# Rotary attention with even and odd features in tiles of their own: q and k projected once, k for the kept positions, high halves on ScalarE

### What does this kernel compute?

```python
q, k, v = proj(Wq, bq), proj(Wk, bk), proj(Wv, bv)     # 16 heads of 32
def _apply_rope(x, sin, cos):
    x1, x2 = (x[..., 0::2], x[..., 1::2])
    return jnp.concatenate([x1 * cos - x2 * sin, x1 * sin + x2 * cos], axis=-1)
q, k = _apply_rope(q, sin, cos), _apply_rope(k, sin, cos)
...
# softmax over the kept keys, times v, output projection Wo, bias bo
```

### Which lines change?

The weights' rows are ordered so that a tile holds the even features of all eight heads of a unit and another the odd ones. Each is projected once, and VectorE multiplies each by cos and by sin and combines them. k is projected from the 180 kept positions, which are gathered for v already. A unit's preparation is four products in the first four slots of a step instead of eight in eight slots, ScalarE makes the high halves, GpSimd's first four slots are unrolled, and a unit is stored whole, with 24 loads of 16 partitions into the stacks.

```diff
+    n_parts = prepare.get("parts", HU)
+    preparing = lambda step, i: step < U and prepare["per_head"] and (n_parts == HU or (isinstance(i, int) and 2 * i < n_parts))
...
             for step in range(U + 2):
-                if not (on(step - 2) or (preparing(step) and "gpsimd" in prepare)):
-                    continue
-                with pool.Fori(0, HU // 2) as i:
-                    for j in range(2):
-                        slot(step, i, j)
+                if "gpsimd" in prepare:
+                    for i in range(2):
+                        for j in range(2):
+                            slot(step, i, j)
+                if on(step - 2):
+                    with pool.Fori(2 if "gpsimd" in prepare else 0, HU // 2) as i:
+                        for j in range(2):
+                            slot(step, i, j)
...
-    DH, H, HU, NQK = 32, 16, 8, 4 * D
+    DH, H, HU, NQK = 32, 16, 8, 2 * D
...
-        def tensor(pe, u, i, order, n, bank):
+        WIDTH = (S, KEYS)
+
+        def tensor(pe, u, i, j, n, bank):
 
             b, g = divmod(u, 2)
             pe.wait_ge(core.part_free, n + 1)
-            product(nc, bank[:], lambda p, c: w[p][:, ds(i * 2 * P + c * NQK + g * 2 * D + order * P, P)],
-                    lambda p, c: (core.xt_hi, core.xt_lo)[p][:, c * TOK + b * S:c * TOK + (b + 1) * S]
+            at = (g * 4 + i * 2 + j) * P
+            source = (lambda p, c: (core.xt_hi, core.xt_lo)[p][:, c * TOK + b * S:c * TOK + (b + 1) * S]) if i == 0 else (
+                lambda p, c: kept[p][:, (c * NB + b) * KEYS:(c * NB + b + 1) * KEYS])
+            product(nc, bank[:, 0:WIDTH[i]], lambda p, c: w[p][:, c * NQK + at:c * NQK + at + P], source
                     ).then_inc(core.part_full, 1)
...
-            tile = i + 4 * u
+            kind, n_cols = 2 * u + i, WIDTH[i]
+            bias = bias_qk[:, u % 2 * 4 + i * 2 + j:u % 2 * 4 + i * 2 + j + 1]
+            cos, sin = rope[i]
+            if kind:
+                dve.wait_ge(rotated_done, 2 * kind)
             dve.wait_ge(core.part_full, n + 1)
-            nc.vector.scalar_tensor_tensor(turned[order][:], bank[:], bias_qk[:, ds(i * 2 + u % 2 * 8 + order, 1)],
-                                           rope[order][:], ALU.add, ALU.mult).then_inc(core.part_free, 1)
-            if order == 0:
+            nc.vector.scalar_tensor_tensor(by_cos[j][:, 0:n_cols], bank[:, 0:n_cols], bias, cos[:], ALU.add, ALU.mult
+                                           ).then_inc(turned, 1)
+            nc.vector.scalar_tensor_tensor(by_sin[j][:, 0:n_cols], bank[:, 0:n_cols], bias, sin[:], ALU.add, ALU.mult
+                                           ).then_inc(core.part_free, 1)
+            if j == 0:
                 return
+            dve.wait_ge(turned, n + 1)
             dve.wait_ge(core.part_free, n + 2)
-            dve.wait_ge(lo_done, tile + 1)
-            nc.vector.tensor_tensor(rotated[:], turned[0][:], turned[1][:], ALU.add).then_inc(rotated_done, 1)
-            if u >= 1:
-                dve.wait_ge(stored, 64 * (u - 1) + (32 if isinstance(i, int) else 64))
-            dve.wait_ge(rotated_done, tile + 1)
-            nc.vector.tensor_copy(part[0][:, ds(i * S, S)], rotated[:]).then_inc(hi_done, 1)
...
+            if kind:
+                dve.wait_ge(lo_done, 2 * kind)
+            nc.vector.tensor_tensor(rotated[0][:, 0:n_cols], by_cos[0][:, 0:n_cols], by_sin[1][:, 0:n_cols], ALU.subtract
+                                    ).then_inc(rotated_done, 1)
+            nc.vector.tensor_tensor(rotated[1][:, 0:n_cols], by_sin[0][:, 0:n_cols], by_cos[1][:, 0:n_cols], ALU.add
+                                    ).then_inc(rotated_done, 1)
...
+        def scalar(act, u, i, j, n, bank):
+            if j == 0:
+                return
+            if u:
+                act.wait_ge(stored, 64 * u)
+            for x in range(2):
+                act.wait_ge(rotated_done, 2 * (2 * u + i) + x + 1)
+                nc.scalar.copy(halves_of(i, x, 0), rotated[x][:, 0:WIDTH[i]]).then_inc(hi_done, 1)
...
         def sync(sp, u, half):
-            sp.wait_ge(lo_done, 4 * u + 2 * (half + 1) + 1)
-            parts_to_stacks(core, part, (scratch_hi, scratch_lo), stored, load, sp, u, half)
+            if half == 0:
+                sp.wait_ge(lo_done, 4 * (u + 1))
+                for i, scratch in enumerate((q_scratch, k_scratch)):
+                    for n in range(2):
+                        sp.dma_start(scratch[n][u].rearrange("(x p) n -> p x n", p=P),
+                                     part[i][n][:].rearrange("p (x n) -> p x n", x=2)).then_inc(stored, 16)
+                sp.wait_ge(stored, 64 * (u + 1))
+            if u >= 2:
+                sp.wait_ge(core.scores_done, core.heads_scored(u - 2, half))
+            heads = slice(half * HU // 2, (half + 1) * HU // 2)
+            for n, (qp, kp) in enumerate(((0, 0), (1, 0), (0, 1))):
+                for x in range(2):
+                    rows = slice(x * P + half * P // 2, x * P + (half + 1) * P // 2)
+                    for stack, scratch, p in ((q_stack, q_scratch, qp), (k_stack, k_scratch, kp)):
+                        sp.dma_start(stack[u % 2][32 * n + 16 * x:32 * n + 16 * x + 16, :].rearrange("r (h n) -> r h n", h=HU)[:, heads, :],
+                                     scratch[p][u, rows, :].rearrange("(h r) n -> r h n", r=16)
+                                     ).then_inc(core.prepared[u % 2][half], 16)
...
-                  dict(per_head=True, loads=9, tensor=tensor, scalar=lambda *_: None, vector=vector, gpsimd=gpsimd, sync=sync),
+                  dict(per_head=True, parts=4, loads=12, tensor=tensor, scalar=scalar, vector=vector, gpsimd=gpsimd, sync=sync),
```

More of the change, by code:

```diff
@@ L284, in attention @@
     on = lambda u: 0 <= u < U
-    preparing = lambda step: step < U and prepare["per_head"]
+    n_parts = prepare.get("parts", HU)
+    preparing = lambda step, i: step < U and prepare["per_head"] and (n_parts == HU or (isinstance(i, int) and 2 * i < n_parts))
+    core.parts_before_finish = lambda u: 1 + n_parts * min(u + 3, U) + (2 if u + 3 < U else 0)
     halves = lambda n: (range(0, (n + 1) // 2), range((n + 1) // 2, n))
@@ L369, in slot @@
                         max_scores(m, h, ring_use(m, h, half), group_halves[part])
-                    if part == 0 and preparing(step):
-                        prepare["tensor"](pe, step, i, j, HU * step + h, part_bank)
+                    if part == 0 and preparing(step, i):
+                        prepare["tensor"](pe, step, i, j, n_parts * step + h, part_bank)
                 if on(c) and not (c == 0 and isinstance(h, int) and h == 0):
@@ L424, in slot @@
                     exps(step - 2, h, j, tile_halves[0])
-                if preparing(step):
-                    prepare["scalar"](act, step, i, j, HU * step + h, part_bank)
+                if preparing(step, i):
+                    prepare["scalar"](act, step, i, j, n_parts * step + h, part_bank)
                 if on(step - 2):
@@ L430, in _ @@
             for step in range(U + 2):
-                if not (on(step - 2) or preparing(step)):
+                if not (on(step - 2) or preparing(step, 0)):
                     continue
@@ L438, in _ @@
                     slot(step, 1, j)
-                with act.Fori(2, HU // 2) as i:
-                    for j in range(2):
-                        slot(step, i, j)
+                if on(step - 2) or n_parts == HU:
+                    with act.Fori(2, HU // 2) as i:
+                        for j in range(2):
+                            slot(step, i, j)
             finish["scalar"](act, U - 1)
@@ L484, in slot @@
                     maxima(m, h, ring_use(m, h, half), group_halves[0])
-                if preparing(step):
-                    prepare["vector"](dve, step, i, j, HU * step + h, part_bank)
+                if preparing(step, i):
+                    prepare["vector"](dve, step, i, j, n_parts * step + h, part_bank)
                 if on(m):
@@ L535, in slot @@
                                             ALU.subtract).then_inc(lo_done, 1)
-                if preparing(step) and "gpsimd" in prepare:
+                if preparing(step, i) and "gpsimd" in prepare:
                     prepare["gpsimd"](pool, step, i, j)
             for step in range(U + 2):
-                if not (on(step - 2) or (preparing(step) and "gpsimd" in prepare)):
-                    continue
-                with pool.Fori(0, HU // 2) as i:
-                    for j in range(2):
-                        slot(step, i, j)
+                if "gpsimd" in prepare:
[4 more added lines that the diff above has]
+                    with pool.Fori(2 if "gpsimd" in prepare else 0, HU // 2) as i:
+                        for j in range(2):
+                            slot(step, i, j)
         @block.sync
@@ L588, in tensor @@
         pe.wait_ge(core.o_done, cfg.HU * (u + 1) + 2)
```

(77 more changed lines are left out.)

### What does the profiler show before the change?

How to read it: one execution, slowest core, us unless ns; L and a number is a source line. 1 busy time by engine, 2 the same in 40 slices (tenths; PEclk the granted TensorE clock), 3 DMA queues, 4 the chain that set the end, 5 groups by cost and what they waited for, 6 DMA issues and landing times. The chain is left out here.

```text
span 3349.1 us, 47963 instructions
## 1 busy us (share of the span) xinstructions
PE 2562.2 (77%) x16590; PEld 1288.4 (38%) x16590; DVE 1691.1 (50%) x2951; ACT 757.6 (23%) x1251; POOL 675.9 (20%) x340
## 2 busy tenths in 40 slices
PE   1788884078707974788874999919999999999996
PEld 0355552025503432344442444414444444444442
DVE  3455564567557765465666222264344443434433
ACT  2132232213324543021222222211111111111111
POOL 0043342126600000154441222211010111101000
PEclk9899996579958986999976999959999999999998
DMA  4221111442030002111101000021101101000001
GB/s 152 64 65 48 49 33 38 163 95 58 1 150 1 0 0 88 49 49 44 39 27 51 1 0 0 1 75 38 38 0 38 38 0 38 2 36 0 0 0 50
DMA packets 98666, 135.46 MB, mean 40 GB/s; under 512 B 23152, under 2 KB 70384, under 8 KB 95472
## 3 DMA queue, kind: packets, MB, share of 16 engines
q1 hardware_dynamic: 96240, 125.44, 11.9%
q0 software_dynamic: 2304, 8.39, 0.7%
HBM read 104.10 MB, written 29.36 MB: 40 GB/s over the span
## 5 line engine op out<-in xcount | busy, mean ns | idle before, releaser
L569 PE MATMUL bank<-xt_hi,w 128*128 x2048 | 632.3, 386 | 95.1 <-POOL w L1677 95.1
L534 POOL TENSOR_TENSOR p_lo<-p_exp,p_hi 128x1280 f16<-128x1280 f32 (+2 forms) x160 | 433.0, 2706 | 721.8 <-DVE p_hi L454 721.8
L569 PE MATMUL bank<-xt_lo,w 128*128 x1024 | 395.1, 386 | 0.0
L1604 DVE SCALAR_TENSOR_TENSOR inner<-bank,gelu 128x512 f32<-128x512 f32 x128 | 88.5, 692 | 595.6 <-PE bank L569 595.6
L417 ACT ACTIVATE p_exp<-bank 128x512 f32<-128x512 f32 (+4 forms) x512 | 240.7, 516 | 539.8 <-PE bank L320 391.9
L1541 PE MATMUL bank<-w,inner_part 128*128 128x512 f16 x1536 | 342.0, 379 | 0.0
L569 PEld LDWEIGHTS bank<-xt_hi,w 128*128 128x128 f16 x2048 | 203.3, 99 | 348.0 <-issue 114.4
L1677 POOL TENSOR_TENSOR w<-code,s_lo 128x768 f16 x64 | 114.5, 1811 | 913.8 <-DVE w L1648 913.8
L473 DVE TENSOR_REDUCE top<-bank 128x1 f32<-128x512 f32 (+9 forms) x512 | 265.0, 545 | 61.0 <-PE bank L354 46.3
L1571 ACT ACTIVATE gelu<-bank 128x512 f32<-128x512 f32 x128 | 76.4, 597 | 692.0 <-PE bank L569 691.8
L1541 PEld LDWEIGHTS bank<-w,inner_part 128*128 128x128 f16 x1536 | 150.3, 98 | 181.2
(11 more groups left out here) (187 smaller groups left out, 4309.7 us busy)
## 6 DMA issues: line engine op xcount, KB each, us to landing
qk_parts_hi<-qk_part SPq DMA_DIRECT2D x32, 256.0 KB, 2.4
qk_parts_lo<-qk_part SPq DMA_DIRECT2D x32, 256.0 KB, 2.5
q_stack<-qk_parts_hi SPq DMA_DIRECT2D x64, 128.0 KB, 2.2
raw<-in_ctx_t SPq DMA_DIRECT2D x8, 1024.0 KB, 5.9
x<-in_x SPq DMA_DIRECT2D x1, 4096.0 KB, 13.7
raw<-in_x_t SPq DMA_DIRECT2D x4, 1024.0 KB, 6.0
k_stack<-qk_parts_hi SPq DMA_DIRECT2D x32, 128.0 KB, 2.8
q_stack<-qk_parts_lo SPq DMA_DIRECT2D x32, 128.0 KB, 2.4
```

Of the source, the lines that this page charges most:

```text
L534: nc.gpsimd.tensor_tensor(p_lo[j][0:kmax, :], p_exp[j][0:kmax, :], p_hi[j][0:kmax, :], ALU.subtract).then_inc(lo_done, 1)
L569: last = nc.tensor.matmul(out, lhs(a, c), rhs(b, c), start=(c == 0 and n == 0), stop=(c == chunks - 1 and n == 2 and not more))
L1604: nc.vector.scalar_tensor_tensor(inner[n % 2][:], core.psum[2 * (n % 2) + 1][:], H_SCALE / W_SCALE, gelu[n % 2][:], ALU.mult, ALU.mult).th ...
```

### How long did it take before?

| | before |
|---|---|
| median time | 3353.39 us |
| span of the profiled execution | 3349.1 us |
| PE (TensorE matmul) busy | 2562.2 us, 77% |
| DVE (VectorE) busy | 1691.1 us, 50% |
| ACT (ScalarE) busy | 757.6 us, 23% |
| POOL (GpSimd) busy | 675.9 us, 20% |

### Did it help?

The edit saved 1.0% of the run time.

The kernel takes 3316.04 us (median of four runs, 3314.26 to 3326.85) against 3353.84 us for the kernel before on the same chip, 37.8 us less by the medians. Over all the runs its time is 0.9896 of the time before, with a 95% interval of 0.9878 to 0.9913. The forecast was 3280 us, 73 us less. A gain of 1.0% is under the 2% from which a kernel counts as faster here, so the outcome is the "same" to which the prediction gave 0.03. The profiled execution took 3314.26 us.

What follows compares the result with a forecast made beforehand. TensorE was taken as the tighter engine, busy 41.5 of 50 us in a full step. Savings of 43, 25 and about 5 us made 73 us, giving 3280 us, between 3230 and 3318.

Steps and rivals of the forecast that it cites:

- The first two steps: Two steps before 1421 us, 71 us and mostly projection: a third goes, 25 us.
- the split of the weights: Weight split ahead of the rotary attention: loses half of four 2.3 us subtractions, about 5 us.
- the stated range: Whole kernel: a time between 3230 and 3318 us, with 3280 us expected.
- its three terms: Whole kernel: 43 us in six full steps, 25 us in the two steps before, about 5 us in the weight split.
- two thirds of the preparation's cost go: Six full steps of rotary attention: two thirds of about 10.7 us preparation a step go, 43 us.
- late stacks: Rotary attention steps, on the other side: stacks, loaded by 24 transfers per unit, arrive late, 2 us a step.
- ScalarE's waits: Rotary attention steps, on the other side: ScalarE waits for rotated tiles between its exponentials, within 51 us a step.
- the other side: Rotary attention: clock 0.66 in every step, ScalarE waiting, 51 us a step; with late stacks 3361 us.

### Why was the prediction right in direction and twice too large?

**Direction: right.** The change takes TensorE's and VectorE's work for the preparation out of half of each step: cut in its middle, a step has a first half (slots 0 to 3), which still prepares, and a second (slots 4 to 7). In the six full steps the half steps that prepare nothing any more went from 135.9 to 84.0 us; each takes 14.0 us, as the kernel before took for one without preparation (13.7). The other half steps gave 36.3 us back, which leaves 15.6. The first two steps gave another 15.0 us and the split of the weights 5.5, and these three terms make 36.1 of the measured 37.8 us. That the time lies within the stated range, 2 us from its end, is no support for the sum: two of its three terms were much too large.

**The step that failed: two thirds of the preparation's cost go, 43 us over six steps, with late stacks and ScalarE's waits at nothing.** The forecast scaled the cost of preparation with the matmuls that remain (a third of their columns). Measured were 15.6 us, from 290.1 to 274.5. The cost itself, 10.7 us a step, came from a comparison of full steps with the last two steps. Its six steps were read as 280 us, from a row that starts 7 us behind the step's first work, and were 290.1; by half steps the cost is 15.5 us: 9.0 in the second half (22.7 against 13.7) and 6.5 in the first (36.8 with preparation and output projection, 30.3 with the projection alone). After the change it is still 12.4, by the same estimate, and nearly all of it in the first half (41.7 against 29.6). So a third of the columns kept four fifths of the cost: in the first halves, which grew by 36.3 us, TensorE stood 28.7 us longer, and with fewer columns it was still busy 7.7 us longer, at a lower clock.

**The main cause of the shortfall: late stacks, about 18 us.** The unit is stored whole in the middle of a step, and the loads for the next step's first half follow, twelve of them, issued 0.47 us apart on one queue. From the middle of a step to the landing of the last of them are 16 us (about 12 before, with two stores and nine loads), and the second half of the step, freed from preparation, takes 14 (22.7 before). So TensorE stands at the start of every step, 17.9 us in all in six steps, which it never did before. With the same bytes in six loads instead of twelve the six steps fell by 18.1 us and the kernel to 3299.5 us; with the rows in the same new order but still twelve loads they took 273.0 us and the kernel 3322. The longer way through the queue and the shorter half step made the transfer late together: the old 12 us would still have fitted into 14. The prediction had this wait among its risks, at 2 us a step (3 were measured), but not in the sum.

**The second cause: ScalarE, 7 to 8 us.** The prediction counted the casts as gone from VectorE and nothing for ScalarE, but ScalarE's casts stand between the two exponentials of a head, behind a rotation that isn't there yet. ScalarE stood for it 46.5 us in six steps. With the casts behind both exponentials, the steps fell by 6.8 us, and by 8.2 on top of the six loads. Moving work to an engine with 23% of busy time cost time because of where in its order it was put. With both edits the six steps take 248.2 us, 41.9 less than before the change, and the kernel 3290.4. That this is near the 43 us that were forecast is luck: the forecast took two thirds of 10.7 us a step, and 41.9 us are under half of six times 15.5.

**A third wait, seen in the trace alone: GpSimd.** Ahead of its product with v, TensorE waits for GpSimd's low halves of the exponentials, 2.12 us each before and after. In the six first halves this wait was 4.1 us before the change, 15.3 after it and 16.8 with both edits. With both edits the first halves are 10.1 us longer than before the change (164.3 against 154.2), and TensorE's busy time in them is not (127.5 against 129.6), so what is left is standing, and this wait alone grew by 12.7 us. No run took it away: that it is the cause is likely and not shown.

**The clock: it fell as the other side had it, and its price is known only in part.** The forecast's other side was a clock of 0.66 in every step with ScalarE's waits, 51 us a step, and with late stacks 3361 us in all. All three came: over the six steps the granted clock fell from 0.94 to 0.69, to 0.50 to 0.53 in the half steps without preparation and 0.67 to 0.83 in those with it, from 0.86 to 1.0. But a step took 45.7 us on average and not 51, and 48.4 before. Twenty-four unused matmuls a step, added to the kernel with both edits, raised the clock of the half steps without preparation to 0.81 to 0.90. They took at most about 7 us from the half steps behind, beyond the stack wait that they also shortened, and added 14.8 us where they stood. What the low clock costs inside the half steps with preparation was not measured: in those without output projection no run raised it above 0.86. The Trainium skill, "TensorE: Matmul & The Clock Gate", Part 1, says that the throttled state is the default and that activity releases it; the traces agree in that the half steps at 0.50 to 0.55, nearly all of the time at 1.2 GHz, had 0.81 to 0.90 once these matmuls stood in them.

**The first two steps: 15.0 us instead of 25.** From the first product to the end of step 1 it went from 68.9 to 53.9 us. The prediction let a third of their 71 us go. The projection got shorter, but the first maxima need the first stack, and TensorE stood 15.1 us for it: a unit is now stored whole before its first load, and no other work is there to hide behind. With six loads instead of twelve this wait was 12.3 us and the two steps 2.3 us shorter; no run took away the rest.

**The weights' split: right.** Half of four 2.3 us subtractions were to go, about 5 us; each fell to 1.2 us and the stretch from the first cast to the first product from 65.5 to 60.0 us.

What stays open is why first halves without output projection take 22.0 us with both edits and the filler, where the kernel before took 19.7 to 20.1 with more columns. In one such pair (22.0 and 19.7 us) TensorE waits 3.1 us for GpSimd against 1.0 and is busy 17.5 us against 16.5; the crowding into four slots, this wait and the clock inside them weren't told apart by a run.

### What carries over to other kernels?

A stage that gets faster shortens the time behind which transfers were hidden: count the issues in series on the queue, from the last producer to the landing, and compare that with the stage as it will be, not as it is. Work moved to an idle engine must come in its order after what that engine's consumers wait for. A cost that was read as a difference between stages can't be scaled with the number of matmuls unless it is seen that these set it in every part of the stage.

### What did the runs show of the hardware?

In the row of twelve loads after the change, each load but the first took 0.43 us of issue on its queue and 0.47 us from one to the next, whether it moves 22.5 KB or 64 KB, so twelve loads are 5.6 us of queue before the last one's 2.0 us to landing begin. The Trainium skill, "DMA: Bandwidth & Descriptors", Anatomy of one DMA, gives about 2.0 us as the fixed cost of a transfer, for the path through GpSimd; these loads, from SyncE's queue, took as long, 2.0 to 2.2 us from issue to landing in the median. The issue time in series comes on top, and here it was the part that mattered.

VectorE's cast of the high half of the exponentials takes 0.69 us in the median of the six steps and took 2.02 when GpSimd's subtractions ran beside it (kernel after):

```profile
1647.82 0.69 DVE L447 CAST p_hi<-p_exp 90x1024 f16<-90x1024 f32 x1 [0.73 <-ACT p_exp L409]
...
1650.34 2.02 DVE L447 CAST p_hi<-p_exp 90x1024 f16<-90x1024 f32 x1
1650.66 2.72 POOL L1317 TENSOR_TENSOR qk_part<-rotated,qk_part 128x512 f16<-128x512 f32 x2
```

Not every subtraction goes with a long cast: the cast at 1430.49 us, which ran beside one of 128x180, took 0.68 us. That GpSimd is the cause is not shown; no run took the two apart.
